# Lead-in of a two-way scan and feed-forward kernel: one copy and one half moved, weights centred on another engine, last tiles handled singly

**Profiler page.** The page is one execution under the profiler, slowest core; times in us unless marked ns, Lnnn a source line. Parts: engine busy times, 40 slices in busy tenths (PEclk is TensorE's granted clock), DMA queues, the critical chain, the costliest instruction groups (busy, mean ns, idle before and its releaser), DMA issues.

```text
span 531.5 us, 7142 instructions
## 1 busy us (share of the span) xinstructions
PE 511.1 (96%) x2322; PEld 416.0 (78%) x2322; DVE 414.4 (78%) x679; ACT 410.0 (77%) x669; POOL 383.5 (72%) x265
## 2 busy tenths in 40 slices
PE   8999997959999999999999999999999999999995
PEld 5588876848888888888888888888888887777784
DVE  8999998286879477986679478897479587887585
ACT  3756593567879888898888888798888978888872
POOL 7999375538866787686876768586895756699973
PEclk9999998979999999999999999999999999999999
DMA  8426987542556846476446847558344657441233
GB/s 283 191 81 180 205 188 228 149 118 62 177 160 197 226 131 178 121 215 162 160 160 160 226 110 217 159 174 221 138 152 111 155 158 237 117 162 41 81 118 120
DMA packets 24437, 85.41 MB, mean 161 GB/s; under 512 B 2896, under 2 KB 3920, under 8 KB 20304
## 3 DMA queue, kind: packets, MB, share of 16 engines
q1 hardware_dynamic: 19792, 68.17, 37.4%
q0 software_dynamic: 4608, 16.78, 17.2%
HBM read 68.16 MB, written 16.78 MB: 160 GB/s over the span
## 4 chain that ended last, share of the span: by engine, by line
PE 69%; POOL 4%; ACT 2%; issue 1%; DVE 1%; POOLq 0%; ACTq 0%
PE pu L431 14%; PE pf L507 8%; PE py L457 8%; PE py L467 8%; PE py L459 8%; PE pf L502 8%; PE pu L437 7%; PE pf L489 4%; POOL st_lo L938 2%; PE pu L507 2%; POOL s_lo L952 1%; PE pu L502 1%; ACT st_hi L640 1%; ACT g L699 1%; POOL g L967 0%
## 5 line engine op out<-in xcount | busy, mean ns | idle before, releaser
L457 PE MATMUL py<-st_hi,ct_hi 128*128 128x512 f32 x256 | 103.8, 406 | 5.8 <-ACT py L674 5.6
L967 POOL TENSOR_TENSOR g<-g 128x1024 f32<-128x1024 f32 x32 | 76.7, 2400 | 35.4 <-ACT g L699 35.4
L459 PE MATMUL py<-st_hi,ct_lo 128*128 128x512 f32 x256 | 101.3, 396 | 0.0
L938 POOL TENSOR_TENSOR st_lo<-st,st_hi 128x1024 fp32r<-128x1024 f32 x32 | 77.0, 2406 | 24.1 <-ACT st_hi L640 24.1
L1110 DVE TENSOR_TENSOR prod<-pu,tab 128x1024 f32<-128x1024 f32 x30 | 36.7, 1224 | 71.6 <-PE pu L437 70.5
L952 POOL TENSOR_TENSOR s_lo<-g,s_hi 128x1024 fp32r<-128x1024 f32 x32 | 77.7, 2429 | 17.3 <-ACT s_hi L720 17.3
L674 ACT ACTIVATE py<-x_b,d_sb 128x512 f32<-128x512 f32 x124 | 80.8, 684 | 5.2 <-ACT g L699 0.4
L699 ACT ACTIVATE g<-py 128x1024 f32<-128x1024 f32 x64 | 65.1, 1017 | 24.4 <-PE py L467 24.4
L467 PE MATMUL py<-st_lo,ct_hi 128*128 128x512 f32 x256 | 69.5, 394 | 0.3 <-POOL st_lo L938 0.3
L926 POOL TENSOR_TENSOR x_lo<-x_a,x_hi 128x1024 fp32r<-128x1024 f32 x24 | 57.7, 2404 | 11.8 <-ACT x_hi L634 11.8
L457 PEld LDWEIGHTS py<-st_hi,ct_hi 128*128 128x128 f32 x256 | 48.8, 190 | 18.4 <-issue 8.0
(11 more groups left out here) (170 smaller groups left out, 1035.0 us busy)
## 6 DMA issues: line engine op xcount, KB each, us to landing
x_b<-x_dram SPq DMA_DIRECT2D x29, 1024.0 KB, 5.7
g<-x_dram POOLq DMA_DIRECT2D x32, 512.0 KB, 7.7
out_dram<-res SPq DMA_DIRECT2D x64, 256.0 KB, 2.0
x_a<-x_dram SPq DMA_DIRECT2D x28, 512.0 KB, 4.5
x_b<-x_dram SPq DMA_DIRECT2D x4, 512.0 KB, 7.5
g<-ct_dram SPq DMA_DIRECT2D x1, 1024.0 KB, 8.4
g<-wt_dram SPq DMA_DIRECT2D x1, 1024.0 KB, 11.2
x_a<-x_dram SPq DMA_DIRECT2D x1, 1024.0 KB, 6.9
```

Of the source, the lines that this page charges most:

```text
L457: nc.tensor.matmul(py[:, k, :], ct_hi[:, 2 * d + c, P * h:P * h + P], st_hi[:, c, :], start=False, stop=False, skip_group_check=True)
L459: mm = nc.tensor.matmul(py[:, k, :], ct_lo[:, 2 * d + c, P * h:P * h + P], st_hi[:, c, :], start=False, stop=False, skip_group_check=True)
L938: nc.gpsimd.tensor_tensor(st_lo[:, :, :], st[:, :, :], st_hi[:, :, :].bitcast(f32), ALU.subtract).then_inc(st_lo_ready, 1)
L967: nc.gpsimd.tensor_tensor(total, total, g2[:, e, :, :], ALU.add).then_inc(added, 1)
```

**Old kernel.**

- profiled execution / its span: 533.72 us / 531.5 us
- TensorE matmul busy: 511.1 us (96%)
- VectorE busy: 414.4 us (78%)
- ScalarE busy: 410.0 us (77%)
- GpSimd busy: 383.5 us (72%)
- mean granted TensorE clock: 0.989
- GpSimd 128x1024 add or subtract: 2400 to 2429 ns each

**Computes.**

```python
def _s5(x, ...):                       # once forward, once on the flipped sequence
    Lambda_bar = jnp.exp(Lam * Delta)                      # 128 complex states
    B_bar = ((Lambda_bar - 1.0) / Lam_safe)[:, None] * B_tilde
    Bu = x.astype(jnp.complex64) @ B_bar.T
    _, xs = jax.lax.associative_scan(_bin_op, (La, Bu), axis=1)
    ys = jnp.real(xs @ C_tilde.T) + D * x
    return jax.nn.gelu(ys, approximate=False)

w_ternary = clip(round(weight / scale), -1, 1)             # scale = max(mean|weight|, 1e-5)
x = _layernorm(x + y_f + flip(y_b))
x = _layernorm(x + einsum('bsi,oi->bso', x, w_ternary * scale))
```

**Change tried.** ScalarE writes the put-back of half 9 one half earlier, and the second half of the split of visit 5 after the seeds in half 7. The centring of the weights moves from VectorE (4 operations on the row means in PSUM) to GpSimd (2 operations on a copy of the row means that ScalarE makes in SBUF). For the last pair, mean, variance, power and shift are made tile by tile, VectorE's last pass is cut into two column halves, and the second half is stored through ScalarE's queue.

```diff
@@ -230,6 +230,7 @@
         magic_ready, round_ready, parts_ready = sem("magic_ready"), sem("round_ready"), sem("parts_ready")
         over_h_r_ready = sem("over_h_r_ready")
         ternary_ready, row_means, wc_ready = sem("ternary_ready"), sem("row_means"), sem("wc_ready")
+        means_kept = sem("means_kept")
         setup_step, pool_step, scale_ready = sem("setup_step"), sem("pool_step"), sem("scale_ready")
 
         x_first = [[sem(f"x_first_{i}_{e}") for e in range(2)] for i in range(2)]
@@ -309,6 +310,8 @@
 
         BETWEEN = (6, 7)
 
+        LATE_HALF = (7,)
+
 
         OTHER = NUMBER[TAIL[0]]
 
@@ -356,11 +359,15 @@
                 b, c, _ = FEEDS[f]
                 for k in range(2):
                     t = 2 * half + k
+                    columns = slice(0, H)
                     if pair == PAIRS[END] and k == 1:
+
                         sp.wait_ge(last_ready, 1)
+                        columns = slice(0, H // 2)
                     else:
                         sp.wait_ge(final_ready, 2 * pair + k + 1)
-                    sp.dma_start(out_d[NK * b + c, P * t:P * t + P, :], res[:, t, :]).then_inc(stored[t], 16)
+                    sp.dma_start(out_d[NK * b + c, P * t:P * t + P, columns], res[:, t, columns])\
+                      .then_inc(stored[t], 16)
 
             sp.dma_start(par[:, :], par_d).then_inc(par_loaded, 16)
             for e in range(2):
@@ -389,7 +396,7 @@
                 if q in PAIRS:
                     store(PAIRS[q])
             for t in range(TB):
-                sp.wait_ge(stored[t], 16 * len(FEEDS))
+                sp.wait_ge(stored[t], 16 * (len(FEEDS) + (t == TB - 1)))
 
         @block.tensor
         def _(pe):
@@ -472,7 +479,7 @@
                 pe.wait_ge(r_ready, pair + 1)
                 if pair == 0:
                     pe.wait_ge(ident_ready, 2)
-                    pe.wait_ge(wc_ready, HB)
+                    pe.wait_ge(wc_ready, 2)
 
                     pe.wait_ge(st_ready, NUMBER[scan_of(LEAD - 1)] + 1)
                 before = SET_BEFORE[pair]
@@ -642,6 +649,10 @@
                 edge = T - 1 if d == F_ else 0
                 nc.scalar.activation(carry[:, d, b % 2, :], st[:, :, edge], ACT.Copy).then_inc(carried, 1)
 
+            def keep_means():
+                act.wait_ge(row_means, 1)
+                nc.scalar.activation(square[:, 0, :], pf[:, 1, :], ACT.Copy).then_inc(means_kept, 1)
+
             def waiting_input(q):
 
                 s = HALVES[q].scan
@@ -649,7 +660,8 @@
                 if q < LEAD:
 
                     act.wait_ge(rotated, MADE_AT[s] + 1)
-                    act.wait_ge(wc_ready, HB)
+                    act.wait_ge(scale_ready, 1)
+                    act.wait_ge(means_kept, 1)
                 else:
                     act.wait_ge(rotated, min(max(MADE_AT[s] + 1, q), NV))
                     act.wait_ge(st_ready, NUMBER[s])
@@ -722,6 +734,9 @@
             def sums(pair):
                 if pair:
                     act.wait_ge(eps_ready, pair)
+                else:
+
+                    act.wait_ge(wc_ready, 2)
                 if pair >= 2:
                     act.wait_ge(var_ready, pair - 1)
                 for k in range(2):
@@ -748,6 +763,16 @@
                         act.wait_ge(stored[tile % TB], 16 * (tile // TB))
                     nc.scalar.activation(res[:, tile % TB, :], feed_bank(pf, pu, pair, k), ACT.Identity,
                                          bias=shift[:, k:k + 1], scale=rstd[:, k:k + 1]).then_inc(final_ready, 1)
+
+            def store_last_half():
+                pair, k = PAIRS[END], 1
+                f, half = divmod(pair, 2)
+                b, c, _ = FEEDS[f]
+                t = 2 * half + k
+                columns = slice(H // 2, H)
+                act.wait_ge(last_ready, 2)
+                nc.scalar.dma_start(out_d[NK * b + c, P * t:P * t + P, columns], res[:, t, columns])\
+                  .then_inc(stored[t], 16)
 
             first_turn()
             weights_high(F_)
@@ -768,11 +793,13 @@
                 if n is not None:
                     gelu(n, 0)
                     seeds(n, 1)
+                if q == LEAD - 2:
+                    waiting_input(q + 1)
                 if splits(q):
                     x_high(splits(q), 0)
+                if splits(q) and q not in LATE_HALF:
                     x_high(splits(q), 1)
                 if q == LEAD - 1:
-                    waiting_input(q)
                     scaled(PAIRS[LEAD])
                     high(PAIRS[LEAD])
                 if q in SPLIT_OF:
@@ -784,6 +811,9 @@
                     out_weights_high(F_)
                 elif q + 1 in Y_OF and Y_OF[q + 1]:
                     seeds(Y_OF[q + 1], 0)
+                if q in LATE_HALF:
+                    x_high(splits(q), 1)
+                    keep_means()
                 if q == 2:
                     out_weights_high(B_)
                 if q == 6:
@@ -838,6 +868,7 @@
                     scaled(PAIRS[q + 2])
                 final(PAIRS[q - 1])
             final(PAIRS[END])
+            store_last_half()
 
         @block.gpsimd
         def _(pool):
@@ -946,11 +977,29 @@
                 pool.wait_ge(rstd_ready, pair + 1)
                 nc.gpsimd.tensor_tensor(shift[:, :], neg_mean[:, :], rstd[:, :], ALU.mult).then_inc(shift_ready, 1)
 
+            def tile_factors(pair, k):
+                pool.wait_ge(var_ready, pair + k + 1)
+                if k == 0:
+                    pool.wait_ge(final_ready, 2 * pair)
+                one = slice(k, k + 1)
+                nc.gpsimd.tensor_tensor(rstd[:, one], var[:, one], minus_half[:, one], ALU.pow).then_inc(rstd_ready, 1)
+                pool.wait_ge(rstd_ready, pair + k + 1)
+                nc.gpsimd.tensor_tensor(shift[:, one], neg_mean[:, one], rstd[:, one], ALU.mult)\
+                  .then_inc(shift_ready, 1)
+
             def sum_low(pair):
                 f, e = divmod(pair, 2)
                 pool.wait_ge(s_hi_ready, pair + 1)
                 nc.gpsimd.tensor_tensor(s_lo[:, pair % 2, :, :], g[:, G_SLOT[FEEDS[f][0:2]], :, W * e:W * e + W],
                                         s_hi[:, pair % 2, :, :].bitcast(f32), ALU.subtract).then_inc(s_lo_ready, 1)
+
+            def centre_setup():
+                pool.wait_ge(means_kept, 1)
+                means = square[:, 0:1, :].to_broadcast([P, 2, H])
+                for e in range(2):
+                    h = slice(2 * e, 2 * e + 2)
+                    nc.gpsimd.tensor_tensor(wc[:, h, :], wc[:, h, :].bitcast(f32), means, ALU.subtract)\
+                      .then_inc(wc_ready, 1)
 
             def add(n, e):
                 s = SCANNED[n]
@@ -986,12 +1035,15 @@
                     x_low(splits(q), 0)
                 if q in SPLIT_OF:
                     states_low(SPLIT_OF[q])
-                if splits(q):
+                if splits(q) and q not in LATE_HALF:
                     x_low(splits(q), 1)
                 if q == LEAD - 1:
                     sum_low(PAIRS[LEAD])
                 if n is not None:
                     add(n, 1)
+                if q in LATE_HALF:
+                    x_low(splits(q), 1)
+                    centre_setup()
                 if q == 0:
                     out_weights_low(F_)
                     out_weights_turn(B_)
@@ -1021,7 +1073,9 @@
             for q in range(ALONE, END + 1):
                 if q < END:
                     sum_low(PAIRS[q + 1])
-                norm_factors(PAIRS[q])
+                    norm_factors(PAIRS[q])
+            tile_factors(PAIRS[END], 0)
+            tile_factors(PAIRS[END], 1)
 
         @block.vector
         def _(dve):
@@ -1086,11 +1140,6 @@
                 dve.wait_ge(parts_ready, 1)
                 V.tensor_scalar(wc[:, :, :], rounded, 2.0, -1.0, ALU.min, ALU.add).then_inc(ternary_ready, 1)
 
-            def centre_setup():
-                dve.wait_ge(row_means, 1)
-                for h in range(HB):
-                    V.tensor_tensor(wc[:, h, :], wc[:, h, :].bitcast(f32), pf[:, 1, :], ALU.subtract).then_inc(wc_ready, 1)
-
             def wide(d, c):
                 return tab[:, d, c:c + 1, :].to_broadcast([P, 2, T])
 
@@ -1218,12 +1267,26 @@
                     op = V.tensor_scalar(var[:, k:k + 1], mv[:, k, 1:2], r_var[:, pair % 2, k:k + 1], None, ALU.add)
                 op.then_inc(var_ready, 1)
 
-            def final(pair, k):
-                tile = 2 * pair + k
-                dve.wait_ge(shift_ready, pair + 1)
-                dve.wait_ge(stored[tile % TB], 16 * (tile // TB))
-                V.tensor_scalar(res[:, tile % TB, :], feed_bank(pf, pu, pair, k), rstd[:, k:k + 1], shift[:, k:k + 1],
-                                ALU.mult, ALU.add).then_inc(last_ready, 1)
+
+            def tile_variance(pair, k):
+                dve.wait_ge(w_stats, 2 * pair + k + 1)
+                V.bn_aggr(mv[:, k, :], stats[:, k, :]).then_inc(w_moments, 1)
```

(28 more changed lines are left out.)

**Outcome.** Run time went down by 2.3%.

The kernel took 521.2 us (median, 520.92 to 521.49 in 4 runs) against 533.62 us of the kernel before (4 runs): a ratio of 0.9766, with a 95% interval of 0.9749 to 0.9783. That is 12.4 us less, where 11.0 us less had been forecast. The span fell by as much, from 531.5 to 519.1 us.

The account below looks back on a forecast made before the run. TensorE, busy for 96% of the span, was taken to bound the kernel. The terms summed as 533.7 - 11.7 (stops) + 1.0 (GpSimd) - 0.3 (end) = 522.7 us, range 520.0 to 526.5 us.

Parts of the forecast that it names:

- Each stop was taken to cost its wait: Around the start of the feed-forward stage: waits 2.85 and 4.49 us, slow clock 1.7 and 1.8, slow transposes 0.9; 11.7 us gained.
- The states were taken to be paced by the put-back: Before the transposes: put-back ends near 92 us, states near 101, ahead of TensorE, reaching the transposes near 105, not 114.
- The 1.00 us wait for the seeds behind the transposes: TensorE's wait behind the transposes: 1.00 us, not counted as gain, since the seeds still follow the transposes closely.
- 1.0 us was taken back: GpSimd takes on two subtractions of about 2.4 us; its lower halves come just in time, so 1 us is lost.
- Handling the last two tiles one by one: After the last matmul: chain hardly shorter, final pass split in two with half a store behind it; 0.3 us gained.
- The way to a slower kernel: GpSimd's 4.8 us hold up the states' low halves, scans slip, waits return, about 2.5 us added: 536 us; slower 0.03.

**Why the prediction was right.**

The main cause of the 12.4 us: two copies on ScalarE (half of the split of an input, and the put-back of waiting input into PSUM) stood in an order in which TensorE had to stop for them, twice, during the filling of the pipeline. Without the two stops TensorE reaches the first feed-forward matmul at 109.82 us instead of 121.47 us, 11.65 us earlier, and keeps 11.4 us of that to its last matmul. The remaining 1.0 us comes at the end.

- **Each stop was taken to cost its wait (2.85 and 4.49 us) and the slow clock behind it (4.4 us), 11.7 us in all: right.** With only the half of the input split moved behind the seeds the kernel took 529.02 us against 534.73 us; with only the put-back moved it took 527.01 us. Their spans were 4.8 and 6.6 us shorter than the 531.5 us of the kernel before, and with the 1.0 us of the end that is 12.4 us, the whole change (531.5 to 519.1 us). That it adds up to the tenth is partly luck, since the first input landed at different times. From an output product near 79 us, which no part of the change has touched yet, to the first feed-forward matmul, the two moves alone win 5.1 and 7.0 us, and the kernel after wins 11.7 us: 0.4 us less than the sum, of which 0.24 us is its longer wait for the seeds. About a third of the whole is clock: TensorE's busy time for the same matmuls fell from 511.1 to 507.0 us, and the mean granted clock rose from 0.989 to 0.998. These are one execution each; in seven executions of the kernel before, the clock varied from 0.984 to 0.992 and the span with it, from 532.9 to 529.6 us, so the agreement of 11.7 with 11.65 us to less than 0.1 us is luck too.
- **The states were taken to be paced by the put-back, and so to move ahead of TensorE: right.** The forecast had the put-back end near 92 us, the states near 101 us and the transposes near 105 us. The put-back ended at 91.92 us, the states came at 101.27 us in place of 113.9 us, and TensorE reached the transposes at 104.72 us. Where only the half was moved, VectorE's scan still waited 7.94 us for the put-back, and TensorE 4.49 us for the states, all of it earlier in the span.
- **The 1.00 us wait for the seeds behind the transposes was taken to stay: right.** It is 1.24 us now; the transposes themselves take 1.04 us instead of 1.94 us, so TensorE is ready for the seeds sooner.
- **1.0 us was taken back, on the ground that GpSimd, which takes on two subtractions, delivers its low halves just in time: this step failed.** GpSimd did become busy without a break from 88.6 to 98.5 us, and VectorE once waited 1.37 us for it. TensorE's waits for the low halves of the states, however, sum to 0.4 us in the whole span, against 0.3 us before. TensorE, which sets the time, hardly waited for GpSimd, so the delay cost next to nothing. The 8.7 us for which the forecast saw GpSimd idle there were misread as well: that gap of the kernel before ends at 115.15 us, while the subtractions ran from 88.42 to 93.44 us, in a stretch (88.6 to 98.5 us) in which GpSimd had been free for 3.8 of 9.9 us. With the centring back on VectorE the kernel took 520.6 us against 521.2 us: the move to GpSimd bought nothing, since VectorE stood idle for 2.54 us just where its 2.48 us of centring fit in. If it cost anything, it was the 0.3 us by which both kernels with the centring on GpSimd take longer between the first feed-forward matmul and the last matmul; the cause of these 0.3 us stays open.
- **Handling the last two tiles one by one was put at 0.3 us: it is 1.0 us, the term that was mis-sized.** The calculation shortened by only 0.15 us, from 3.34 to 3.19 us between the last matmul and the last pass. What was overlooked is the store. Before, both tiles of the last pair were ready together, so the store of the one was issued behind the other on the same queue (at 528.4 and 528.7 us), and the slower landing took 2.3 us. Now the first tile leaves with the pass that ended at 515.77 us, and the last piece is 128 KB on a queue of its own, landing after 1.7 us. That saves about 0.3 us of issue and 0.6 us of landing. With the end handled as before, and all else as after, the span behind the last matmul was again 6.45 us. Which of the three, the earlier first tile, the half size or the second queue, gives how much was not tried apart.
- **The way to a slower kernel, GpSimd's subtractions holding up the scans (536 us), did not come about.** The scan that waited for the put-back before started at 95.09 us, 12.6 us earlier, and it did not wait.

The forecast had 10.7 us (11.7 - 1.0) for the middle, where 11.4 us came, and 0.3 us for the end, where 1.0 us came: 0.7 us more each, which is the distance from 522.7 to 521.2 us. Both misses lie on the same side; none hides another.

**What to carry to other kernels.**

Where the bounding engine stops, look for the instruction that stands at the head of a helper engine's list and waits for something else than what the bounding engine needs; where its own reader comes later, it can go behind, as the half of the input split did here without a new wait of TensorE. Price such a stop at its wait plus the slow matmuls behind it, here 2.85 and 4.49 us of wait with 4.1 us of busy time on top. Check whether the next stop moves forward with the first one that is removed, since only then the gains add; here its waits stayed the same to the hundredth, 4.5 us earlier. Before work is moved to another engine, see whether the old one was idle at that place: here it was, and the move won nothing.

**What the hardware showed that was not expected.**

The clock's part first. In the kernel with only the half of the input split moved, after TensorE had been idle for 4.49 us, the granted clock was 0.50 in the 2.9 us of the transposes, which is the lower level, 1.2 GHz; the next output matmuls followed one another every 0.43 us (113.45 to 113.88), at full clock every 0.23 us. The Trainium skill, on the page "TensorE: Matmul & The Clock Gate", section "Part 1: The HAM clock gate (the "warmup" mystery)", says that throttled is the default and that activity releases it; these rows agree in that the clock was low after the idle time and back at 1.00 from 117 to 120 us, after TensorE had worked again. A stop of 1.24 us, in the kernel after, left the clock at 1.00. The same stop need not cost the same each time: behind 2.85 us of idle time the kernel before still ran five output matmuls in 1.26 us (88.62 to 89.88), about one every 0.25 us, before they slowed to one every 0.43 us, while with only the put-back moved they came every 0.38 to 0.43 us at once behind 2.84 us. Over whole executions the kernel before spread from 531.82 to 535.16 us (seven runs, mean clock 0.984 to 0.992), and the kernel after, without the stops, from 520.92 to 521.49 us (four runs).

The first input lands at different times, though all six kernels start alike: TensorE's first input products began between 7.05 and 7.87 us in the six profiled executions. A difference of half a microsecond between two of these spans is therefore not yet a difference between the kernels.

A store of half the size is not twice as fast: 128 KB landed 1.7 us after issue, 256 KB after 2.0 us. The Trainium skill, on the page "DMA: Bandwidth & Descriptors", section "Anatomy of one DMA — SWDGE (gpsimd) path", gives a fixed part of about 2.0 us for transfers issued by GpSimd. These stores went through the queues of the sync engine and ScalarE; they agree that most of the time does not shrink with the size, though the whole of the small one took less than that figure.
